# A graph network kernel whose middle stage is written out in a given instruction order, with three smaller moves in its edge passes

## The chip, the cores and the metric

The kernel runs on one core of a Trainium2 chip. The metric is the device time of one execution in microseconds (us). Everything is fp32.

## The reference, cut to what matters

Four graph layers follow one another on 100,000 nodes of 64 channels and 25,000 edges (sorted by their end `dst`); each is followed by `x = layernorm(x + layer(x))`.

```
L0: z = [x[dst], x[src], edge_attr];  agg = segsum(sigmoid(z Wf + bf) * softplus(z Ws + bs), dst);  relu(x + agg)
L1: attention over the edges of each row (8 heads of 8): softmax within the segment, segsum of xp * alpha
L2: relu((x - norm_in * segsum((x * norm_out)[src], dst)) W2' + b2)
L3: m = x W; mean, min, max, std of edge messages per dst; a linear map; then a GRU cell with x as its state
```

A node with no edge gets nothing from the sums. For such a node layers 2 and 3 are a fixed chain of small matrix products: layernorm, product with W2, relu, add, layernorm (the reciprocal root as an Ln and an Exp), three gates, layernorm.

## The kernel before, in words

The program has these stages in order of time; engines are synchronised by semaphores alone, and each engine works its instructions strictly in the order written.

1. **Sort** of the edges' keys on VectorE, up to about 300 us, overlapped with the first pass.
2. **First pass** `la(i)`, 17 rounds of three chunks (`W = 3`) of 512 edges: the messages of layer 0, written to `M`. GpSimd gathers the node rows with indirect DMAs (`edge_ends`). In the same rounds a dense part (`d1_centre` and what follows it) does relu, add and layernorm of layer 0 for all nodes, in two halves of 125 x 1600 elements a round, and writes them to `T`.
3. **Between the passes** GpSimd gathers edge ids with `dst_rows(i)`: 12 indirect DMAs a round, for the first `DFIRST = 5` rounds of layer 1. Then it waits until `M` is complete.
4. **L0** `l0(i)`, 17 rounds: 12 gathers from `M` (`messages`) and 12 scatters into `T` (`rows_new`) a round.
5. **L1** `l1(i)`, 17 rounds: 24 gathers from `T` a round (`gathers1`), and from the round in which `dst_rows(5)` is due also its 12 gathers of ids. The new rows go to `H1`.
6. **Kept rows**: after the last gather from `T`, the rows of `H1` are loaded into six tiles (`kept_rows_in`, on SyncE's queue) and scattered into `T` by GpSimd (`kept_rows_out`), 49 chunks of 4 scatters. All other engines wait for the last of them.
7. **Merged stage** `tail(i)`, 25 rounds: four groups of 1000 nodes (`DW = 4`) go through layers 2 and 3 as nodes without edges, beside two chunks of layer 2's edge work (`L2W = 2`). The groups form two pairs, (0, 1) and (2, 3). Both pairs use the same two pairs of PSUM banks, `dps = by_pair(ps[2], ps[3])`, and the same work tiles, so pair B starts when pair A is through. A group's chain on TensorE is z, h, c3, v3, gr, gz, gh, gi, c4, v4, out: z and out are four 128x128 transposes each, the other nine are products of 128x128 by 128x512. Between two of them stand one or more steps on ScalarE (relu, sq3, ln3, r3, r, zg, n, sq4, ln4, r4) and VectorE (y3, x3, q, a, nx, unx, y4, x4). The rows of a group are normalised first (`rows_mean`, `rows_square`, `rows_var`, `rows_rstd`, `rows_norm`). The edge work is pack, z, norm/nout, center, sq, var, ln, rstd, x2, msg, agg, aggn, h, relu, y3, out.
8. **L3** `l3(r)`: layer 3 for the edges, already written out in a fixed order of single steps (class `Plan`).

The merged stage is a hardware loop (`over_rounds`): a first round, a loop whose waits compare with a register's value, and a last round. Its order is by pairs, for example on ScalarE:

```
l2_pack(i); dense_layer2(i, PAIR_A); dense_gates(i, PAIR_A)
l2_rows_in(i); dense_new(i, PAIR_A); rows_square(i, PAIR_B)
l2_square(i); dense_norm(i, PAIR_A); l2_rstd(i)
rows_rstd(i, PAIR_B); dense_rows_out(i, PAIR_A)
dense_layer2(i, PAIR_B); dense_gates(i, PAIR_B)
...
```

`dense_new` ends with a load of the table set for Ln and Exp; the load for the sigmoid is put in by the compiler.

Of the kernel before, what the change touches and what calls it, by code (L numbers as in the profile page):

```python
# [41 lines left out]
ALU = mybir.AluOpType  # L42
# [18 lines left out]
DFIRST = 5  # L61
# [12 lines left out]
PAIR_A, PAIR_B = (0, 1), (2, 3)  # L74
# [75 lines left out]
def gnn_kernel(nc, x, src, dst, ea128, ea4, node_vec, Wf, bf, Ws, bs, W1, a_src, a_dst, W2, b2,  # L150
               W3, We, be, Wpre, bpre, Wpost, bpost, Wih, bih, Whh, bhh,
               k_mats, k_idx, k_sign, out, T, X3, H1, H3, EC, KD, MK, CN):
    with ExitStack() as ctx:
# [198 lines left out]
        class Pass:  # L352
            def __init__(self, name, pe, act, dve, queues=("gst", "sst", "mk", "gat", "sca"), width=W):
# [10 lines left out]
                  ("z", "ea", ("ea4", "src", "xd"), "sabs", "exps", "log", "gate", "out"),  # L364
# [38 lines left out]
        def kept_total(b):  # L403
            return 64 * len([c for c in EDGE_CHUNKS if c % KB == b])
        L2 = Pass("l2", ("z", "norm", "center", "var", "h", "out"),
                  ("pack", "z", "nout", "sq", "ln", "rstd", "relu", "out"),
                  ("fsel", "srcf", "x2", "msg", "agg", "aggn", "y3"), ("mk", "gat"), L2W)
# [41 lines left out]
        def paired(*names):  # L449
            return [(name, g) for pair in (PAIR_A, PAIR_B) for name in names for g in pair]  # L450

        R_act = Steps(sem("s_dn_ract"), paired("square", "ln", "rstd"))
        R_dve = Steps(sem("s_dn_rdve"), paired("sum", "mean", "centered", "sumsq", "norm"))
# [3 lines left out]
        D_pe = Steps(sem("s_dn_pe"), paired("z", "h", "c3", "v3", "gr", "gz", "gh", "gi", "c4", "v4", "out"))  # L457
        D_act = Steps(sem("s_dn_act"), paired("z", "relu", "sq3", "ln3", "r3", "r", "zg", "n",
                                              "sq4", "ln4", "r4", "out"))
        D_dve = Steps(sem("s_dn_dve"), paired("y3", "x3", "q", "a", "nx", "unx", "y4", "x4"))  # L460
# [150 lines left out]
        def _(sp):  # L611
# [71 lines left out]
            dense1_out(1)  # L683
# [26 lines left out]
            for i in range(2, ROUNDS):  # L710
                if i + 1 < ROUNDS:
                    la_in(i + 1)
                    dense1_in(i + 1)
                la_out(i)
                dense1_out(i)
# [59 lines left out]
            def dense_in(i, pair):  # L775
                for g in pair:
                    after(R_dve, i - 1, "centered", g)
                    sp.dma_start(dn[0:DP, g, :, :], dense_rows(i, g, T)).then_inc(dn_sem[g], 16)

            def dense_out(i, pair):  # L780
                for g in pair:
                    after(D_act, i, "out", g)
                    sp.dma_start(dense_rows(i, g, out), do[g][0:DP, :, :]).then_inc(do_sem[g], 16)

            def l2_in(i):
                for g in G2:
                    after(L2.dve, i - 1, "agg", g)
                    sp.dma_start(mk[:, g, 0:CH], RW[R_NEXT, bass.ds(chunk2(i, g) * CH, CH)].partition_broadcast(P)).then_inc(L2.mk[g], 16)
                for g in G2:
                    after(L2.dve, i - 1, "aggn", g)  # L790
                    sp.dma_start(nin2[g][U, :], RW[R_NIN, bass.ds(chunk2(i, g) * CH, CH)].partition_broadcast(C)).then_inc(cn_sem[g], 16)

            def l2_out(i):
                for g in G2:
                    after(L2.act, i, "out", g)
# [3 lines left out]
            def tail(i, more=True):  # L799
                if more:  # L800
                    dense_in(i + 1, PAIR_A)
                dense_out(i, PAIR_A)
                if more:
                    dense_in(i + 1, PAIR_B)
                    l2_in(i + 1)
                dense_out(i, PAIR_B)
                l2_out(i)
            dense_in(0, PAIR_A)
            dense_in(0, PAIR_B)
            l2_in(0)  # L810
            over_rounds(sp, tail, DROUNDS - 1)
            tail(DROUNDS - 1, more=False)
# [74 lines left out]
        def _(pool):  # L887
# [136 lines left out]
            for i in range(ROUNDS2):  # L1024
                for g in G2:
                    c = chunk2(i, g)
                    if i:
                        pool.wait_ge(L2.act.sem, L2.act.at(i - 1, "pack", g))
                        pool.wait_ge(L2.pe.sem, L2.pe.at(i - 1, "norm", g))
                        pool.wait_ge(L2.dve.sem, L2.dve.at(i - 1, "srcf", g))  # L1030
                    for t in range(4):
                        gather_all(gat[:, g, t, 0:TW], T, index(I_DSTC, c, t), L2.gat[g])
                        gather_all(gat[:, g, t, TW:2 * TW], T, index(I_SRCD, c, t), L2.gat[g])
# [40 lines left out]
        def _(dve):  # L1074
# [21 lines left out]
            for S in (LA.dve, L0.dve, L1.dve, L2.dve, D_dve, R_dve):  # L1096
# [6 lines left out]
            def d1_centre(i, h):  # L1103
                dve.wait_ge(s_d1l[h], 16 * i)
                if i > 1:
                    dve.wait_ge(s_d1o[h], 16 * i - 16)
                stt(d1_dve.done("y"), d1o_h[h], d1x_h[h], 0.0, d1x_h[h], ALU.max, ALU.add)
                after_(d1_dve, i, "y", h)
                dve.reduce_sum(d1_sums(0, h), d1o_h[h], AX_X).then_inc(d1_dve.done("sum"), 1)  # L1109
# [4 lines left out]
                tt(d1_dve.done("centered"), d1o_h[h], d1o_h[h], per_row(d1_sums(0, h)), ALU.subtract)  # L1114

            def la(i):
                L = LA
                for g in G:
# [1514 lines left out]
```

## Time and profile before

| | |
|---|---|
| time, median of 3 runs (lowest to highest) | 4617.93 us (4613.6 to 4622.03) |
| the profiled execution | 4617.23 us, its span 4615.4 us |
| busy share: TensorE, VectorE, ScalarE, GpSimd | 57%, 57%, 49%, 54% |
| first pass, L0, L1 (start to start, us) | about 172 to 733, to 1272, to 2017 |
| kept rows, merged stage, L3 | 2017 to 2272, to about 3960, to 4615 |

An idle engine costs nothing where another sets the pace, so the shares are to be read by stage. Times in the rows are counted from the span's start.

### The profile page before, as it was taken

How to read it: one execution, taken by the hardware profiler on the slowest of the kernel's cores; microseconds unless marked ns; L12 is line 12 of the kernel's file. 1: busy time of each engine (PE TensorE's matmuls, PEld its weight loads, DVE VectorE, ACT ScalarE, POOL GpSimd, SP SyncE). 2: the span in 40 equal slices, each digit the busy share in tenths (PEclk: the TensorE clock that was granted, in tenths of full speed). 3: DMA queues.
4: the chain of work that ended last, by engine and by line, in shares of the span. 5: the costliest groups of instructions: out<-in, count | busy, mean ns of one | idle time of the engine just before them, and what ended most of it. 6: DMA issues, size and time to landing. Idle time of an engine off the chain costs nothing.

```text
span 4615.4 us, 43836 instructions
## 1 busy us (share of the span) xinstructions
PE 2615.0 (57%) x7625; PEld 1185.4 (26%) x7625; DVE 2632.8 (57%) x4035; ACT 2250.2 (49%) x4035; POOL 2509.5 (54%) x2386
## 2 busy tenths in 40 slices
PE   0334444545522222220177877787778778699997
PEld 0223222112211111110033333333333333233332
DVE  7677775332346655640065556565555655488785
ACT  0245553222223222220077776776677767476674
POOL 7778864777767777757622212221221221477773
PEclk9866665555555555555599999999999999799998
DMA  5245443222222121122222222222222121455541
GB/s 70 78 148 177 172 148 101 63 66 59 61 44 51 36 50 36 46 53 51 53 55 63 56 61 58 56 62 60 61 53 64 53 68 43 112 149 150 149 147 56
DMA packets 360126, 362.71 MB, mean 79 GB/s; under 512 B 229255, under 2 KB 246368, under 8 KB 359902
## 3 DMA queue, kind: packets, MB, share of 16 engines
q1 hardware_dynamic: 265610, 289.02, 20.6%
q0 software_dynamic: 75584, 72.08, 7.5%
q10 hardware_dynamic: 18836, 0.60, 0.3%
q8 instruction: 28, 0.46, 0.0%
q14 instruction: 68, 0.56, 0.0%
HBM read 261.57 MB, written 107.16 MB: 80 GB/s over the span
## 4 chain that ended last, share of the span: by engine, by line
PE 40%; DVE 18%; issue 14%; POOL 13%; ACT 10%; DMA 3%; ACTq 1%; DVEq 1%; SPq 0%; POOLq 0%
PE ps L1762 29%; PE ps L2011 6%; POOL T L920 5%; POOL gat L911 3%; ACT ksign L2141 3%; POOL eca L911 3%; DVE sc L1094 3%; PE ps L1780 3%; DVE ksign L1082 2%; DVE d1s L1109 1%; DVE d1o L1091 1%; DVE d1s L1138 1%; ACT pk L2141 1%; DVE lists L1082 1%; PE ps L1961 1%
## 5 line engine op out<-in xcount | busy, mean ns | idle before, releaser
L911 POOL DMA_INDIRECT gat<-T,idx x596 | 598.7, 1005 | 1267.8 <-PE ps L1961 1065.9
L1786 PE MATMUL ps<-mats,ksign 64*128 64x64 f32 (+1 forms) x540 | 85.9, 305 | 734.2 <-DVE ksign L1082 734.2
L1082 DVE TENSOR_TENSOR ksign<-ps,ksign 128x512 f32<-128x512 f32 (+1 forms) x208 | 141.9, 689 | 609.5 <-ACT ksign L2141 608.4
L1762 PE MATMUL ps<-ksign,mats 128*128 128x512 f32 (+1 forms) x636 | 390.6, 724 | 152.5 <-DVE ksign L1091 99.3
L911 POOL DMA_INDIRECT sc<-in_x,idxo x288 | 325.0, 1129 | 90.1 <-issue 85.4
L1780 PE MATMUL ps<-mats,pk 128*128 128x128 f32 x536 | 120.4, 389 | 445.0 <-DVE pk L1082 242.4
L2141 ACT ACTIVATE ksign<-ps 128x512 f32<-128x512 f32 (+1 forms) x276 | 164.4, 596 | 352.6 <-PE ps L1762 287.6
L920 POOL DMA_INDIRECT out<-ot,idx x196 | 210.7, 1075 | 125.0 <-issue 57.6
L1786 PEld LDWEIGHTS ps<-mats,ksign 64*128 64x128 f32 (+1 forms) x540 | 63.4, 185 | 819.5 <-issue 615.3
L915 POOL DMA_INDIRECT d1x<-X,idx x196 | 236.8, 1208 | 67.0 <-issue 55.5
L911 POOL DMA_INDIRECT eca<-M,idx x196 | 188.9, 964 | 126.3 <-issue 66.4
L911 POOL DMA_INDIRECT idxo<-in_dst,idx x196 | 220.3, 1124 | 59.7 <-issue 59.4
L1762 PE MATMUL ps<-ksign,dg 128*128 128x512 f32 x428 | 221.2, 598 | 52.8 <-DVE ksign L1082 52.8
L920 POOL DMA_INDIRECT T<-ot,idx x196 | 205.6, 1049 | 73.2 <-issue 54.0
L920 POOL DMA_INDIRECT T<-eca,idx x196 | 193.5, 987 | 87.3 <-issue 58.2
L1762 PE MATMUL ps<-sf,mats 128*128 128x512 f32 (+1 forms) x368 | 227.3, 704 | 3.7 <-DVE sf L1091 0.4
L911 POOL DMA_INDIRECT gat<-T,idxo x196 | 196.8, 1004 | 59.8 <-issue 59.5
L1082 DVE TENSOR_TENSOR ksign<-ksign 128x512 f32<-128x512 f32 (+1 forms) x185 | 125.1, 691 | 177.4 <-ACT ksign L2141 176.9
L1780 PEld LDWEIGHTS ps<-mats,pk 128*128 128x128 f32 x536 | 90.0, 200 | 466.7 <-issue 464.7
L1762 PEld LDWEIGHTS ps<-ksign,mats 128*128 128x128 f32 (+1 forms) x636 | 110.2, 198 | 383.8 <-issue 327.9
L1762 PE MATMUL ps<-lists,dg 128*128 128x512 f32 x400 | 204.2, 592 | 0.0
L1477 DVE TENSOR_REDUCE d1s<-dn 128x8 f32<-128x512 f32 x100 | 63.6, 676 | 233.4 <-DMA dn<-T 233.4
(463 smaller groups left out, 7382.9 us busy)
## 6 DMA issues: line engine op xcount, KB each, us to landing
mk<-MK SPq DMA_DIRECT2D x102, 256.0 KB, 3.4
T<-d1o SPq DMA_DIRECT2D x32, 805.7 KB
dn<-T SPq DMA_DIRECT2D x100, 257.8 KB
d1x<-in_x SPq DMA_DIRECT2D x32, 781.2 KB
out<-sc SPq DMA_DIRECT2D x100, 250.0 KB
M<-dn SPq DMA_DIRECT2D x51, 266.0 KB, 10.1
mk<-RW SPq DMA_DIRECT2D x50, 256.0 KB, 3.9
sc<-EAT SPq DMA_DIRECT2D x25, 512.0 KB
```

What stands on the lines that cost most here:

```text
L911: pool.indirect_dma_start(out=dest, out_offset=None, in_=table, in_offset=bass.IndirectOffsetOnAxis(ap=index, axis=0)).then_inc(done, 16)
L915: pool.indirect_dma_start(out=dest, out_offset=None, in_=table, in_offset=bass.IndirectOffsetOnAxis(ap=index, axis=0), bounds_check=bound, ...
L920: pool.indirect_dma_start(out=table, out_offset=bass.IndirectOffsetOnAxis(ap=index, axis=0), in_=source, in_offset=None, bounds_check=node ...
L1082: dve.tensor_tensor(out_, a, b, op).then_inc(done, 1)
L1091: dve.scalar_tensor_tensor(out=out_, in0=a, scalar=s, in1=b, op0=op0, op1=op1).then_inc(done, 1)
L1094: dve.tensor_tensor_scan(out=out_, data0=d0, data1=d1, initial=initial, op0=op0, op1=op1).then_inc(done, 1)
L1477: dve.reduce_sum(ds[:, g, 0, :], dn[:, g, :, 0:C], AX_X).then_inc(R_dve.done("sum"), 1)
L1762: m = pe.matmul(dest, lhsT, rhs, start=(k == 0), stop=(k == len(parts) - 1))
L1780: m = pe.transpose(dest[:, blk[t]], a, ident)
L1786: m = pe.transpose(dest[:, rows * t:rows * (t + 1)], a[0:rows, blk[t]], ident[0:rows, 0:rows])
L2011: return pe.matmul(dest, lhsT, rhs, start=first, stop=final)
L2141: act.activation(*args, **kw).then_inc(name_done, 1)
```

## The change

- **Merged stage.** The four programs (SyncE, VectorE, TensorE, ScalarE) list single steps in one given order, under `Plan` semaphore counts, and all rounds are written out (`for i in range(-1, DROUNDS)`, each step skipped outside 0 to 24). No arithmetic step is added or taken away; waits have constants in place of registers. Some buffer waits change: a group's z waits for the other pair's x4 in place of its out, and c3 for that out.
- **Ids.** `DFIRST` 5 to 9.
- **Kept rows.** The six first `kept_rows_in` are issued after round 13 of `l1` in place of round 15.
- **First pass.** `d1_norm` and `d1_rstd` of a round move to the start of the next, `d1_centre(i, 0)` ahead of the three `core` steps, the nine copies `ea4`, `src`, `xd` behind `gate`, and `y` is written to `d1r`.

```diff
-DFIRST = 5
+DFIRST = 9
+KEPT_AT = ROUNDS - 3
...
-            over_rounds(sp, l1, ROUNDS - 1)
+            over_rounds(sp, l1, KEPT_AT)
             for g in G:
-                sp.wait_ge(h1_sem[g], 16 * (ROUNDS - 1))
+                sp.wait_ge(h1_sem[g], 16 * KEPT_AT)
             for c in EDGE_CHUNKS[:KB]:
                 kept_rows_in(c)
+            for i in range(KEPT_AT, ROUNDS - 1):
+                l1(i)
             l1_out(ROUNDS - 1)
...
             def la(i):
                 L = LA
+                if i > 1:
+                    d1_norm(i - 1)
                 for g in G:
                     after_(L.act, i, "sabs", g)
...
+                if i:
+                    d1_centre(i, 0)
                 for g in G:
                     after_(L.act, i, "log", g)
...
-            over_rounds(pe, tail, DROUNDS - 1)
-            tail(DROUNDS - 1)
+            for i in range(-1, DROUNDS):
+                tail(i)
```

TensorE's new order in a round (d = dense step of a group, e = edge step of a chunk):

```
d z0 z1 h0 h1 | e norm1 | d c3_0 c3_1 v3_0 | e z1 | d v3_1 | e norm0 | d gz0 gr0 | e z0 | d gr1 gz1 gh0 gh1 gi0 gi1
e center0 center1 | d c4_0 | e var0 | d c4_1 v4_0 v4_1 out0 | e var1 | d out1
d z2 z3 h2 h3 c3_2 c3_3 v3_2 v3_3 gr2 gz3 gr3 gz2 gh2 gh3 gi2 gi3 | e h1 h0 | d c4_2 c4_3 v4_2 v4_3 | e out1 | d out2 | e out0 | d out3
```

ScalarE's, with `T` for the load of the Ln/Exp set and `rows` for steps of the normalisation of groups ahead:

```
z0 z1 relu0 relu1 pack0 sq3_0 pack1 sq3_1 ln3_0 r3_0 ln3_1 r3_1 nout1 r0 ez0 r1 ez1 zg0 zg1 rows.square3 nout0 n0 n1
esq0 T esq1 sq4_0 eln0 rows.square2 sq4_1 rows.ln3 ln4_0 rows.rstd3 r4_0 ln4_1 rows.ln2 r4_1 erstd0 rows.rstd2 eln1 erstd1
z2 z3 out1 relu2 out0 relu3 sq3_2 sq3_3 ln3_2 r3_2 ln3_3 r3_3 r2 zg3 r3 zg2 n2 n3 rows.square1' T erelu0 rows.square0' erelu1
sq4_2 sq4_3 ln4_2 rows.ln0' r4_2 ln4_3 eout1 r4_3 rows.ln1' rows.rstd0' rows.rstd1' eout0 out2 out3
```

## Rows read from the trace of the kernel before

**Rows 1.** Busy us (count) per engine in three stretches, then clock, DMA share, GB/s.

```profile
300.00:620.00 320.00, 142.50 (x485) 91.59 (x483) 243.89 (x211) 167.47 (x361) 257.81 (x205) 0.66 0.49 171
...
3000.00:3100.00 100.00, 80.04 (x227) 35.34 (x228) 61.55 (x104) 71.50 (x122) 16.06 (x16) 0.95 0.23 65
4200.00:4300.00 100.00, 94.68 (x294) 35.75 (x293) 82.33 (x108) 70.38 (x106) 79.58 (x68) 1.00 0.50 146
```

**Rows 2.** Chain of work that ended last, first and last of 25 gate blocks.

```profile
2306.63 6.88 PE ps L1762 x16
...
3902.01 6.88 PE ps L1762 x16
```

**Rows 3.** Timeline, second half of a merged round: start, length, instruction [idle before].

```profile
2885.01 1.10 PE L1762 MATMUL ps<-sf,mats 128*128 128x512 f32 x2
...
2886.14 0.60 ACT L2141 ACTIVATE ksign<-ps 128x512 f32<-128x512 f32 x1 [0.19 <-PE ps L1762]
...
2886.88 1.10 PE L1762 MATMUL ps<-ksign,mats 128*128 128x512 f32 x2
...
2890.20 0.69 DVE L1082 TENSOR_TENSOR ksign<-ps,ksign 128x512 f32<-128x512 f32 x1 [2.23 <-ACT ksign L2141]
...
2891.04 0.63 PE L1786 MATMUL ps<-mats,ksign 128*128 128x128 f32 x4 [1.33 <-DVE ksign L1082]
...
2892.96 1.12 PE L1780 MATMUL ps<-mats,pk 128*128 128x128 f32 x8 [0.69 <-ACT sc L2141]
...
2894.21 0.62 ACT L2141 ACTIVATE ksign<-ps 128x512 f32<-128x512 f32 x1
```

**Rows 4.** Timeline, end of the first half of a merged round.

```profile
2846.80 1.15 ACT L2141 ACTIVATE pk<-z 128x512 f32<-128x512 f32 x2
...
2848.72 1.55 PE L1762 MATMUL ps<-d1x,mats 128*128 128x512 f32 x2 [3.00 <-ACT d1x L2141]
...
2861.54 1.94 PE L1780 MATMUL ps<-mats,pk 128*128 128x128 f32 x8 [2.15 <-ACT sc L2141]
```

**Rows 5.** Groups of ScalarE over 24 merged rounds: count, busy us, mean ns, idle before.

```profile
L2141 ACT ACT_TABLE_LOAD x49 | 62.9, 1283 | 0.9
```

**Rows 6.** SyncE's queue in L1: one mask load per round.

```profile
1437.45 5.99 SPq L704 DMA_DIRECT2D mk<-MK  x3
...
1474.94 5.99 SPq L704 DMA_DIRECT2D mk<-MK  x3
...
1519.21 5.99 SPq L704 DMA_DIRECT2D mk<-MK  x3
...
1567.14 5.99 SPq L704 DMA_DIRECT2D mk<-MK  x3
```

**Rows 7.** GpSimd between the passes; the first row is the id gathers' group.

```profile
L911 POOL DMA_INDIRECT idxo<-in_dst,idx x196: 943/947/2381, 579.1 to 1977.5; - x196
...
672.20 0.95 POOL L911 DMA_INDIRECT idxo<-in_dst,idx  x1 [0.30 <-issue]
732.98 1.99 POOL L911 DMA_INDIRECT eca<-M,idx  x1 [59.83 <-DMA M<-dn]
...
777.90 1.01 POOL L920 DMA_INDIRECT T<-ot,idx  x1 [5.86 <-ACT ot L2141]
```

**Rows 8.** Timeline of the first pass, TensorE's first product of two rounds.

```profile
421.99 2.04 PE L1762 MATMUL ps<-z,w_fs_z 128*128 128x512 f32 x2 [6.11 <-ACT ear L2141]
...
453.63 2.05 PE L1762 MATMUL ps<-z,w_fs_z 128*128 128x512 f32 x2 [6.56 <-ACT ear L2141]
```

**Rows 9.** SyncE's queue and GpSimd around the kept rows.

```profile
2013.28 4.00 SPq L739 DMA_DIRECT2D eca<-H  x6
2046.16 1.52 SPq L750 DMA_DIRECT2D H<-ot  x3
...
2016.78 1.01 POOL L920 DMA_INDIRECT T<-eca,idx  x1 [26.86 <-DMA eca<-H]
...
2051.07 0.97 POOL L920 DMA_INDIRECT T<-eca,idx  x1 [1.27 <-DMA eca<-H]
```

More of the change, by code:

```diff
@@ L1475, in rows_mean, with rows_sum @@
+            def rows_sum(i, g):
+                if step(i):
                     dve.wait_ge(dn_sem[g], 16 * (i + 1))
[L1476 to L1484 removed]
@@ L1486, in rows_var @@
[L1486 to L1495 removed]
+                    wait(R_dve, "norm", g, i - 1)
@@ L1947, in dense_rows_out, with step @@
[L1947 to L1959 removed]
+            def step(i):
+                return 0 <= i < DROUNDS
@@ L1960, in l2_rows_in, with l2_z, l2_norm @@
+            def l2_z(i, g):
+                if step(i):
+                    wait(L2_act, "pack", g, i)
+                    wait(L2_act, "relu", g, i - 1)
+                    turn(ps[g][0], [pk2[g][:, t, :] for t in range(4)], L2_pe.done(("z", g), i))
+            def l2_norm(i, g):
+                if step(i):
+                    wait(L2_dve, "msg", g, i - 1)
+                    wait(L2_act, "out", g, i - 1)
+                    pe.wait_ge(l2_gat[g], 128 * (i + 1))
                     for t in range(4):
@@ new lines, in wait, with wait_turn, tables, rows_square @@
+            def wait(plan, name, g, i):
+                plan.after(act.wait_ge, (name, g), i)
+            def wait_turn(plan, name, g, i):
+                j, k = turn_before(i, g)
+                plan.after(act.wait_ge, (name, k), j)
+            def tables(i):
+                if step(i):
+                    act.preload_act_table_set(LN_EXP)
+            def rows_square(i, g):
+                if step(i):
+                    wait(R_dve, "centered", g, i)
+                    wait_turn(D_pe, "z", g, i)
+                    run(R_act.done(("square", g), i), dpkr[g], dzr[g], ACT.Square)
@@ new lines, in rows_ln, with rows_rstd @@
+            def rows_ln(i, g):
+                if step(i):
+                    wait(R_dve, "sumsq", g, i)
+                    run(R_act.done(("ln", g), i), ds[:, g, 2, :], ds[:, g, 1, :], ACT.Ln, scale=1.0 / C, bias=eps_col[:, :])
+            def rows_rstd(i, g):
+                if step(i):
+                    wait(R_act, "ln", g, i)
+                    wait(R_dve, "norm", g, i - 1)
+                    run(R_act.done(("rstd", g), i), ds[:, g, 3, :], ds[:, g, 2, :], ACT.Exp, scale=-0.5)
@@ new lines, in dense_z, with dense_relu @@
+            def dense_z(i, g):
+                if step(i):
+                    wait(D_pe, "z", g, i)
+                    wait_turn(D_dve, "x4", g, i)
+                    wait_turn(D_pe, "out", g, i)
+                    run(D_act.done(("z", g), i), wd[g][3][:, :], dps[g][0][:, :], ACT.Copy)
+            def dense_relu(i, g):
+                if step(i):
+                    wait(D_pe, "h", g, i)
+                    run(D_act.done(("relu", g), i), wd[g][4][:, :], dps[g][0][:, :], ACT.Relu, bias=b2_col[:, :])
```

956 lines of the change are left out of this document (561 added, 395 removed), and 19 rows, old and new, of tables (D_act, D_dve, D_pe).

## The prediction

> **What bounds the kernel now.** I first cut the span into stretches of 100 us and read which engine is full in each, then the waits inside one round of each stage that the change touches. L1 is paced by GpSimd once its rounds hold 36 indirect DMAs: the mask loads, one a round, stand 37.5 us apart while a round has only its 24 gathers, and 47.9 us apart with the 12 id gathers; the round between took 44.3 [rows 6]. The merged stage is paced by no full engine: TensorE is busy 80 of 100 us, ScalarE 72, VectorE 62, GpSimd 16, where L3, written out in single steps already, has TensorE at 95 of 100 [rows 1]. What paces it is a chain of dependent steps: the first and the last gate block lie 24 rounds apart, (3902.01 - 2306.63) / 24 = 66.47 us a round [rows 2]. Pair B's z starts at 2861.54 [rows 4] and the next pair A's at 2892.96 [rows 3], so B's half takes 31.4 us and A's 35.1, A's being the one with most of the edge work threaded in. The reader is to see in rows 3 the price of each hand-over, and in rows 4 where A's half loses time.
>
> **Prices of the chain** [rows 3]. TensorE product to the ScalarE step that reads it: 2886.14 - 2885.01 = 1.13 us. ScalarE to TensorE: 2886.88 - 2886.14 = 0.74; I take the same for ScalarE to VectorE, VectorE to ScalarE. VectorE to TensorE: 2891.04 - 2890.20 = 0.84. Products behind one another on a full-speed TensorE follow at 0.86 (the block of 8 gate products, 6.88, [rows 2]); a set of four transposes takes about 0.56 (half of 1.12) and is read 0.85 after its start. Steps behind one another on ScalarE or VectorE follow at about 0.6, and at 0.72 (0.69 and a little) where the second needs the first.
>
> **Merged stage, first half.** I walk the new order with these prices from z0 = 0. z on ScalarE 0.85 and 1.45; h 1.6, 2.45; relu 2.7, 3.6; y3 3.5, 4.4; c3 4.4, 5.2; sq3 5.5 and 6.7 (a pack copy stands ahead of the second); v3 6.2, 7.7; ln3, r3, ln3, r3 at 7.4, 8.1, 8.8, 9.5; x3 8.8, 10.25. The gates run from 9.7 without a gap, one set of transposes among them: gi0 15.4, gi1 16.25; a 16.5, 17.4; n 17.3, 18.1. Then nx, unx, y4 of group 0 come first: y4 at 19.4 and 21.6; c4 20.3, 22.4; sq4 21.4, 23.5; v4 23.3, 24.3; r4 25.35 and 26.85, with five small steps between; x4 26.1, 27.6; out 26.9, 28.4. The next z is free at 29.0 but needs the norm of group 2, whose rstd is behind r4: 29.7. Against 35.1 this is 5.4 less. Where it comes from: before, var stands ahead of c4 on TensorE, and the two squares of rows stand ahead of the edge squares on ScalarE, so TensorE sits idle 3.00 us until 2848.72 and then runs at half clock (a pair of instructions 1.55 instead of 1.10) [rows 3, 4]; the new order issues an edge square before the table load and c4_0 before var. The other part is the hand-over between pairs: before, z waits for out on ScalarE, x4 at 2890.20 to z on ScalarE at 2894.21, 4.0 us [rows 3]; now z follows out on TensorE, 2.9.
>
> **Second half.** From z2 = 0: h 1.6, 2.5; relu 2.7 and 3.9 (the two outs of the other pair fill the room, and c3, that now waits for them, is later than both); c3 4.4, 5.55; v3 6.4, 7.4; r3 8.25, 9.6; two scans of 1.3 us stand ahead of x3 on VectorE but are done by then: x3 9.1, 10.4; the gates take gr2, gz3, gr3, gz2, so the second waits for x3_3: gi 15.5, 16.4; n 17.4, 18.2; the edge products h fill TensorE until 21.5; c4 21.6, 22.5. On ScalarE relu of the edges waits for these products and sq4_2 stands behind it: 23.4; r4 26.2, 28.0; the last x4 28.7, out 29.6, next z 30.4. That is 1.0 less than 31.4.
>
> **Clock.** In the stretch above the granted clock is 0.95 of full, and both slow starts of TensorE in a round follow idle time, 3.00 us at 2848.72 and 2.15 us at 2861.54 [rows 1, 4]. The first goes with its wait. The second stands at the seam of the halves, where the new order leaves gaps of 1.8 and 0.7 us; I keep half of its price, some 0.9 us. Round: 29.7 + 30.4 + 0.9 = 61.0. Gain 25 x (66.47 - 61.0) = 137. Bounds: if every step comes as walked and the clock stays full, less a little slack my rounding put in, 58.5 (-199); if both slow starts stay and two unforeseen waits of a step each come in, 64.5 (-49).
>
> **Waits for data in the new order.** GpSimd's gathers for the next round need srcf, now behind y4 and a sum, at about 22.5; 16 gathers at 1.25 end at 43 of 61, and pack of the next round comes at 65: hidden, with 20 us of cover. SyncE's queue waits in the order of the steps' ends; rows are fetched half a round ahead.
>
> **Ids.** DFIRST takes 12 gathers out of four rounds of L1: 4 x (47.9 - 37.5) = 41.6 [rows 6]. They go, 48 in all, into GpSimd's wait of 59.83 us for `M` [rows 7]. There the 60 id gathers from 579.1 to 673.2 took 1.57 each, beside the first pass's traffic; an undisturbed one takes 1.25 (0.95 and 0.30). All 108 at 1.57 would end at 749, messages(0) would start 16 us late, and what is late next is the first scatter, 777.90, which follows messages(0) by way of L0's first round. At 1.25 for the 48 it is 733: no cost. All of it is in the path of L0, which GpSimd paces.
>
> **First pass.** A round takes 453.63 - 421.99 = 31.6 us, and TensorE waits 6.5 of it for ScalarE, which is behind the dense tail [rows 8]. VectorE's own work is 243.89 / 320 of it, 24.1 [rows 1], and the rest is waits for ScalarE. By the new order I make the round 28.7: rstd waits for the last sum and still holds norm up, gate stands behind square of half 0. 14 rounds x 2.9 = 41, so the pass would end near 692. GpSimd does not follow: to 692 at 1.57 it has done 72 of 108, the other 36 at 1.25 end at 737. So messages(0) comes at 737 in place of 733. I take +3 us for the start of L0, bounds -6 (the first scatter as early as its chain allows) and +14 (the pass no shorter). Ids and pass together -38.6. The gain in the first pass itself buys nothing but quiet for the id gathers.
>
> **Kept rows.** GpSimd waits 26.86 us for the first load, until 2016.78 [rows 9]. With the loads done, 24 scatters start at about 1991. But chunk 6 and later are loaded behind `l1_out(16)` in SyncE's queue, at 2046.16, and their first scatter at 2051.07 waited only 1.27 us [rows 9]. The wait moves from ahead of the 24 scatters to behind them. Gain 1.3 us, bounds 0 and 3.
>
> **Sum.** Against 4617.2 us of the profiled execution (median of the runs 4617.9, 0.7 more): +3 - 41.6 - 1.3 - 137 = -177, 4440 us; by the median 4441.
>
> **A rule beside the rows.** The loop's end shows no stall here: before the z of a new round TensorE is idle 0.69 us, ended by ScalarE [rows 3]. The Trainium skill (Runtime: NRT & Kernel Launch, Instruction fetch mechanics) says that a taken branch can force a fetch before the engine goes on, which speaks for writing out; by it the change could gain at most that idle time, some 17 us over 25 rounds, and the trace gives nothing.
>
> **Rivals.**
> - *The tables.* The new order puts a Square of rows between the gates and n, with the sigmoid's set loaded. Before, 49 loads by the compiler stand in 24 rounds, two a round [rows 5]. If Square is not in that set, two more loads of 1.28 us lie in A's chain: 63.6 us a round, 4506. For it: no Square ran there before. Against it: Copies do, without a load. The Trainium skill (ScalarE: Activation LUTs, Table sets: the hidden batching unit) has cheap functions in every set; by it no load comes.
> - *The chain does better*: under 59.3 us a round, total under 4398. The floor is ScalarE's work, 0.715 x 66.5 = 47.6.
> - *Clock and small waits*: 62.5 to 66 us, 4478 to 4566. In-order engines stand behind one late step, as sq4_2 behind the edge relu above.
> - *Merged stage gains nothing*, only L1: 4578.
> - *Slower*: the written-out program feeds its engines too slowly. It must cost over 38.6 + 1.3 + 9 us, some 2.0 a round above 66.47: at 68.4, 4626. Against it: L3, written out, keeps TensorE at 94.68 of 100 with more instructions [rows 1].
>
> **Chances.** Forecast (59.3 to 62.5 a round) 0.55, better 0.17, tables 0.08, clock and waits 0.13, L1 alone 0.04, slower 0.02, balanced 0.01. A change of 0.2% is about what a measurement can tell from none. Faster 0.97, same 0.01, slower 0.02. Range for 8 in 10: 4375 to 4515.
>
> **What the profile would show.** Gate blocks 61 us apart; no 3 us idle before var; 4 table loads a round; nine mask loads 37.5 us apart in L1; GpSimd without its 60 us wait, messages(0) near 737; a wait of some 26 us before the scatter of chunk 6; first pass rounds near 29. I am wrong first if a step stands behind another that I took to be early: each such wait counts 25 times.

## The result and the profile after

The changed kernel takes 4345.2 us (median of 4 runs, 4340.5 to 4348.2) against 4617.0 for the kernel before (4613.6 to 4622.0): a ratio of 0.941, 95% interval 0.9393 to 0.9426, 272 us. The forecast was 4441, its range 4375 to 4515. The direction was right; the time lies 30 us below the range. The profiled execution has a span of 4338.7 us. In one of the experiments below (z waiting for the other pair's out) one of the four executions took 6042 us and the other three 4386 to 4390; nothing here shows why, and that time is left out of its ratio.

Busy time in three stretches (columns as in [rows 1]), after:

```profile
300.00:620.00 320.00, 143.08 (x480) 91.45 (x480) 245.03 (x214) 164.06 (x362) 256.93 (x208) 0.67 0.49 174
3000.00:3100.00 100.00, 87.49 (x264) 39.15 (x264) 71.13 (x116) 81.53 (x138) 30.92 (x32) 1.00 0.29 76
2400.00:3600.00 1200.00, 1048.10 (x3209) 468.80 (x3208) 854.38 (x1394) 983.88 (x1687) 324.16 (x340) 1.00 0.26 70
```

and the last of these stretches before the change:

```profile
2400.00:3600.00 1200.00, 953.35 (x2740) 432.39 (x2740) 711.59 (x1190) 849.31 (x1442) 287.67 (x288) 0.92 0.22 59
```

In the first pass the busy times are as they were. In the merged stage the granted clock (the share of TensorE's full speed that it was allowed) rose from 0.92 to 1.00, and in the same 1200 us TensorE ran 17% more instructions while being busy 10% longer. The chain of work, first and last of 25 gate blocks, after:

```profile
2270.83 5.17 PE ps L1868 x12
...
3636.98 5.17 PE ps L1868 x12
```

(3636.98 - 2270.83) / 24 = 56.9 us a round, where [rows 2] give 66.47 and the forecast had 61.0. 25 x 9.55 = 239 us of the 272 come from here.

The 66.47 is a mean of two kinds of rounds. Here are two neighbouring rounds of the kernel before, each cut from the first of the edges' products h to the next such product, with the granted clock as the third number from the end; all 24 rounds alternate like this (65.1 to 65.4 and 67.6 to 68.0 us):

```profile
2814.72:2882.69 67.97, 54.37 (x154) 24.56 (x153) 39.45 (x67) 47.17 (x81) 16.06 (x16) 0.90 0.22 58
2882.69:2947.82 65.13, 51.36 (x154) 23.43 (x153) 39.45 (x67) 47.12 (x81) 16.06 (x16) 0.95 0.23 60
```

The first product var of the second of them follows a stop as long as the one in [rows 4], and is not slow behind it:

```profile
2915.82 1.10 PE L1762 MATMUL ps<-d1x,mats 128*128 128x512 f32 x2 [3.00 <-ACT d1x L2141]
```

After the change 23 of the 24 rounds take 56.7 to 56.9 us and one 58.5.

The seam between the second half of one round and the first of the next, after. The columns are start, length, instruction and the idle time ahead of it; this answers to [rows 3]:

```profile
2824.11 0.29 ACT L2317 ACTIVATE d1s<-d1s,eps_col 128x8 f32<-128x8 f32 x1
2824.30 0.62 ACT L2317 ACTIVATE ksign<-ksign 128x512 f32<-128x512 f32 x1
...
2824.95 0.69 DVE L1118 TENSOR_TENSOR ksign<-ps,ksign 128x512 f32<-128x512 f32 x1 [1.81 <-ACT ksign L2317]
...
2825.70 0.66 PE L1892 MATMUL ps<-mats,ksign 128*128 128x128 f32 x4 [0.92 <-DVE ksign L1118]
...
2826.54 0.69 DVE L1118 TENSOR_TENSOR sf<-ps,sf 128x512 f32<-128x512 f32 x1 [0.30 <-ACT sf L2317]
...
2827.88 1.25 PE L1886 MATMUL ps<-mats,pk 128*128 128x128 f32 x8
...
2828.58 0.60 ACT L2317 ACTIVATE ksign<-ps 128x512 f32<-128x512 f32 x1
```

From x4 of the first group (2824.95) to z on ScalarE (2828.58) it is 3.6 us, 4.0 before. On TensorE z follows this x4 by 2.9 us (2827.88), and by 2.8 before (2892.96 - 2890.20). The second group's x4 (2826.54), which ends the half, is now 1.6 us behind the first. Two things are to be seen beside that. A step of rows on ScalarE (128x8) is recorded with 0.29 us, and the next step starts 0.19 us after it. And TensorE starts 0.06 us after the VectorE step it waits for has ended (2824.95 + 0.69 = 2825.64), VectorE 0.03 after ScalarE (2824.30 + 0.62 = 2824.92). Before, this row of ScalarE stood ahead of x4:

```profile
2889.46 0.62 ACT L2141 ACTIVATE ksign<-ksign 128x512 f32<-128x512 f32 x1
```

It ends at 2890.08 and x4 starts at 2890.20, 0.12 later; x4 ends at 2890.89 and out starts at 2891.04, 0.15 later [rows 3]. These two hand-overs became 0.1 us cheaper each, and a round's chain has many of their kind.

Groups of ScalarE between two gate blocks 23 rounds apart, after:

```profile
L2317 ACT ACT_TABLE_LOAD x47 | 60.3, 1283 | 0.9
L2523 ACT ACT_TABLE_LOAD x46 | 59.0, 1283 | 0.8
```

93 loads of function tables in 23 rounds are four a round. The Squares of rows between the gates and n brought none.

SyncE's mask loads in L1, GpSimd between the passes and at the kept rows, after (for [rows 6, 7, 9]):

```profile
1594.34 5.99 SPq L736 DMA_DIRECT2D mk<-MK  x3
1631.89 5.99 SPq L736 DMA_DIRECT2D mk<-MK  x3
1676.27 5.99 SPq L736 DMA_DIRECT2D mk<-MK  x3
```

```profile
749.87 0.94 POOL L948 DMA_INDIRECT eca<-M,idx  x1 [0.30 <-issue]
...
787.02 1.01 POOL L957 DMA_INDIRECT T<-ot,idx  x1 [7.11 <-ACT ot L2317]
...
2016.48 0.97 POOL L957 DMA_INDIRECT T<-eca,idx  x1 [25.14 <-DMA eca<-H]
```

L1's rounds keep their 37.5 us until 1631.89 and take 44.4 only there. The wait of some 25 us stands behind the 24 scatters. The first message gather is at 749.87, 16.9 us later than before, the first scatter 9.1 later, and L1's first mask load at 1333.64 in place of 1326.25, 7.4 later.

### The profile page after: what moved, and what is told of

Read it like the earlier page. It is cut to its first block, busy times and chain, and to the rows that moved or that the text cites. A ratio compares the mean times of both kernels' runs of the same rounds, so it can differ in the third digit from the quotient of the medians.

```text
span 4338.7 us, 35848 instructions
## 1 busy us (share of the span) xinstructions
PE 2537.0 (58%) x7625; PEld 1144.3 (26%) x7625; DVE 2654.2 (61%) x4035; ACT 2232.9 (51%) x4035; POOL 2494.6 (57%) x2386
## 4 chain that ended last, share of the span: by engine, by line
PE 36%; POOL 16%; issue 15%; DVE 13%; ACT 6%; DMA 2%; DVEq 1%; ACTq 0%; SPq 0%; POOLq 0%
PE ps L1868 24%; PE ps L2187 6%; POOL T L957 5%; DVE sc L1130 4%; POOL eca L948 4%; POOL idxo L948 3%; POOL gat L948 2%; PE ps L1886 2%; PE ps L1892 2%; DVE ksign L1118 2%; ACT ksign L2317 2%; POOL sc L948 1%; DVE sf L1118 1%; PE ps L2095 1%; ACT pk L2317 1%
## 5 line engine op out<-in xcount | busy, mean ns | idle before, releaser
L948 POOL DMA_INDIRECT gat<-T,idx x596 | 584.9, 981 | 1093.5 <-DVE idx L1127 872.3
L1886 PE MATMUL ps<-mats,pk 128*128 128x128 f32 x536 | 96.2, 321 | 344.3 <-DVE pk L1118 238.4
L957 POOL DMA_INDIRECT out<-ot,idx x196 | 207.9, 1061 | 123.6 <-issue 56.7
L1868 PE MATMUL ps<-sf,mats 128*128 128x512 f32 (+1 forms) x368 | 228.2, 706 | 33.3 <-DVE sf L1127 30.3
L957 POOL DMA_INDIRECT T<-eca,idx x196 | 193.3, 986 | 86.6 <-issue 58.2
L2317 ACT ACTIVATE sf<-sf 128x512 f32<-128x512 f32 (+1 forms) x176 | 110.1, 626 | 168.9 <-DVE sf L1122 166.6
L2317 ACT ACTIVATE z<-ps 128x512 f32<-128x512 f32 (+1 forms) x102 | 58.8, 591 | 247.9 <-PE ps L1886 151.0
```

The source lines that it names most:

```text
L948: pool.indirect_dma_start(out=dest, out_offset=None, in_=table, in_offset=bass.IndirectOffsetOnAxis(ap=index, axis=0)).then_inc(done, 16)
L957: pool.indirect_dma_start(out=table, out_offset=bass.IndirectOffsetOnAxis(ap=index, axis=0), in_=source, in_offset=None, bounds_check=node ...
L1868: m = pe.matmul(dest, lhsT, rhs, start=(k == 0), stop=(k == len(parts) - 1))
L1886: m = pe.transpose(dest[:, blk[t]], a, ident)
L2317: act.activation(*args, **kw).then_inc(name_done, 1)
```

## The experiments

All times are medians of 4 runs, each group measured beside the kernel before on the same chip (4614 to 4619 us). The numbers in brackets are the 95% interval of the ratio to it. Round lengths come from the first and the last edge product h of groups of rounds in each trace, the clock from the stretch 2400 to 3600.

**The two parts alone.** The first kernel has the merged stage of the change and everything else as before, the second the reverse.

```diff
-DFIRST = 9
-KEPT_AT = ROUNDS - 3
+DFIRST = 5
+KEPT_AT = ROUNDS - 1
...
-("z", "ea", "sabs", "exps", "log", "gate", ("ea4", "src", "xd"), "out")
+("z", "ea", ("ea4", "src", "xd"), "sabs", "exps", "log", "gate", "out")
```

> The kernel before with the merged stage of the kernel after alone: ids for five rounds, kept rows after round 15, first pass as before. If the parts add up, it keeps the whole gain of the merged stage, 25 x (66.47 - 56.87) = 240 us: 4617 - 240 = 4377, a merged round of 56.9. The rival is that the parts lean on one another, for example that the stage after it gains from an earlier start of its transfers: then this run and the one with the other three parts alone would not add up to 272, by more than 5 us.

> The kernel before with ids for nine rounds, early kept rows and the shifted first pass, and its old merged stage. By the two profiles the merged stage starts 34.9 us earlier (2236.94 against 2271.89): 4582, and a merged round of 66.5 as before. If the parts lean on one another, off that by more than 5 us.

Measured: 4379.0 (ratio 0.9471 to 0.9503) and 4573.7 (0.9888 to 0.9922). The merged stage is worth 238 us, the rest 43; together 281, where the change has 272. The 9 us too many are more than the 5 that the expectations allow, though each time is known only to some 8 us. The second kernel's trace shows where they can come from: its merged stage has the old code, but the rounds of 68 us come every third time in place of every second, so that a mean round takes 66.15 us, 0.4 less than before.

**Written out, in the old order; and c4 ahead of var, in the old loop.** With c4 the two squares of rows move behind sq4 on ScalarE; the cut shows TensorE's part.

```diff
-            over_rounds(pe, tail, DROUNDS - 1)
+            for i in range(DROUNDS - 1):
+                tail(i)
```

> The kernel before, the merged stage in its old order but written out in all rounds, with constants in the waits. Theory 1 (the order alone makes the gain): a merged round of 66.0 to 66.5, total 4605 to 4617. Theory 2 (the loop and its register waits held every hand-over up a little, and that is what my walk had priced in): a round 2 to 4 us shorter, 62.5 to 64.5, total 4517 to 4567.

```diff
-                l2_var(i)
-                dense_norm(i, PAIR_A)
+                dense_norm(i, PAIR_A, l2_var)
```

> The kernel before with one move in the merged stage: on TensorE the two c4 go ahead of the edge chunks' var, and on ScalarE the two squares of rows go behind sq4. By the theory on record the idle 3.00 us ahead of var go and with them the slow clock after it: 3 to 5 us of a round, 4492 to 4542, a round of 61.5 to 63.5. If the chain is held elsewhere and the squares of rows are merely late next (the norm of the other pair hangs on them), 0 to 1 us a round, 4592 to 4617.

Measured: 4576.4 (0.9896 to 0.9929) and 4583.3 (0.9914 to 0.9947). Both rounds are 64.86 us ((3776.57 - 2349.71) / 22 and (3774.61 - 2347.65) / 22), both clocks 0.95. All theories missed, the two outcomes lying between them. That two edits with nothing in common gave the same round and the same clock was the hint that the clock has a price of its own. One round of the kernel written out:

```profile
2868.62:2933.47 64.85, 51.23 (x153) 23.27 (x152) 39.07 (x67) 46.84 (x81) 15.54 (x16) 0.95 0.23 61
```

All 24 are like it. Against the rounds of the kernel before with the same clock (65.13) the loop costs 0.3 us a round, some 7 us in all. The other 1.4 us a round are the slow products at the round's first z (1.62 us before, 1.12 now) and at var, which every second round had before and none has now, although the stop ahead of var is still there (3.07 us).

**The two together.** The same two edits in one kernel.

> The two single edits of the kernel before together: written out without loops (alone 40.5 us faster) and c4 ahead of var (alone 33.6 us faster). Theory 1 (the clock): both removed the same slow stretch, the one at var and c4 in every second round, so that together they give little more than one: 4565 to 4577 us. Theory 2 (loop and order are costs of their own): they add, 4543 us.

Measured: 4660.2, ratio 1.008 to 1.0114: 43 us slower than the kernel before, although each edit alone made it faster; both theories missed. Its round is (3787.09 - 2353.77) / 21 = 68.25 us. Its merged stretch, and TensorE in one half round:

```profile
2400.00:3600.00 1200.00, 977.63 (x2666) 442.48 (x2664) 689.48 (x1163) 821.18 (x1404) 263.93 (x272) 0.89 0.23 59
```

```profile
2932.43 1.10 PE L1764 MATMUL ps<-sf,mats 128*128 128x512 f32 x2 [2.55 <-DVE sf L1092]
2933.36 1.68 PE L1764 MATMUL ps<-sx,mats 128*128 128x512 f32 x2
2934.84 1.91 PE L1764 MATMUL ps<-d1x,mats 128*128 128x512 f32 x2
...
2944.97 1.94 PE L1782 MATMUL ps<-mats,pk 128*128 128x128 f32 x8 [2.11 <-DVE pk L1083]
2946.83 2.05 PE L1764 MATMUL ps<-ksign,w_bd 128*128 128x512 f32 x2
2948.67 1.92 PE L1764 MATMUL ps<-sf,w_bd 128*128 128x512 f32 x2
```

Products of 1.02 to 1.10 us take 1.7 to 2.05 behind a stop of 2.1 to 2.6 us: TensorE is at the lower of its two levels there (1.2 GHz) and at 2.4 elsewhere. How many such stretches a round has differs from order to order; nothing here foretells it.

**Every long stop filled.** Products that nothing reads keep TensorE at work in its stops: in the old order written out, and in the one with c4 first.

```diff
+            def filler(bank, n, plan=None, name=None, g=0, i=0):
+                if plan is not None:
+                    hold_after(plan, i, name, g)
+                for _ in range(n):
+                    product(bank[:, :], [(center, z2[0][:, :])])
...
                 l2_centre(i)
+                filler(ps[0][0], 3)
...
+                filler(dps[0][1], 2, D_act, "ln4", 0, i)
                 dense_rows_out(i, PAIR_A)
+                filler(dps[0][0], 2)
                 dense_rows_in(i, PAIR_B)
                 dense_layer2(i, PAIR_B)
+                filler(dps[2][0], 2, D_act, "ln3", 2, i)
...
+                filler(dps[2][1], 1, D_act, "ln4", 2, i)
                 dense_rows_out(i, PAIR_B)
```

> The old order written out (4576.4 us, 64.9 us a round, granted clock 0.945 over the merged rounds), with products that nothing reads in all its long stops: three ahead of var, two ahead of the out products of groups 0 and 1, two ahead of z of groups 2 and 3, two ahead of the gates of groups 2 and 3, one ahead of the out products of groups 2 and 3: 250 products more. Theory 1 (the clock is a cost of its own): the clock goes to 0.99 or 1.00, and the round to the old order's length at full clock, 64.9 x 0.945 = 61.3 us at best; with some of the products in the way 61.5 to 63: 4490 to 4530 us. Theory 2 (slow products lie mostly off the path that sets the round): the clock rises and the time stays, 4565 to 4600 us.

> The same with c4 ahead of var (4660.2 us, 68.3 us a round, clock 0.885), two products in the stop ahead of c4 in place of three ahead of var. Theory 1: at full clock this order is a little shorter than the old one, 68.3 x 0.885 = 60.4 us a round at best: 4465 to 4510 us, 150 to 195 us faster than without the products, and no slower than the run beside it. Theory 2: the time follows the order and not the clock, 4640 to 4680 us.

Measured: 4534.1 (0.9806 to 0.9839), 42 us faster than the same kernel without the 250 extra products, and 4511.1 (0.9755 to 0.9788), 149 us faster with 225 more. The old order with stops filled, then c4 first with stops filled:

```profile
2400.00:3600.00 1200.00, 1105.17 (x3274) 483.03 (x3274) 744.47 (x1260) 891.65 (x1524) 294.86 (x304) 1.00 0.24 63
```

```profile
2400.00:3600.00 1200.00, 1098.31 (x3269) 483.59 (x3267) 754.62 (x1271) 898.45 (x1537) 294.85 (x304) 1.00 0.24 63
```

At a clock of 1.00 the rounds are (3795.11 - 2345.17) / 23 = 63.04 and (3779.23 - 2344.70) / 23 = 62.37 us. The times lie 4 and 1 us above the bands of theory 1 and far below those of theory 2: the clock is a cost of its own. c4 ahead of var took 1.6 us off the round in the loop, put 3.4 on it written out, and takes 0.7 off at full clock: the last is its order's worth, the rest the clock's. The estimates "at best" (61.3 and 60.4) were 1.7 to 2.0 too low.

**Single stops filled.** Two products in the stop ahead of var in the kernel with var back ahead of c4 (see below); one more ahead of out; and, in the old order, two ahead of out and two ahead of z.

> The kernel with layer 2's var products back ahead of c4 (4454.6 us), and in TensorE's stop of 2.46 us ahead of the first of them two products more, whose result nothing reads (they write a bank that var overwrites): 50 products more, every one of them extra work. Theory 1 (the clock): what that kernel lost to the changed one, 4.5 us a round, is 1.4 of waiting and 3.1 of two stretches at the lower clock level behind stops (var's products took 1.75 and 1.91 in place of 1.1 and 1.0 us; those at the start of the next half 1.87 and 2.04 in place of 1.26 and 1.13). With the stop filled the first stretch goes: 1.6 a round less, 4415 us; if the second goes with it, 4378 us. Theory 2 (the stop itself is the cost, and the slow products are only how the profile shows it): nothing is won and the products are in the way, 4455 to 4480 us.

> As the run before, with one product more in the stop of 1.15 us ahead of the first out product of groups 0 and 1. Theory 1 (the clock): both slow stretches go, 3.1 us a round: 4378 us, and a granted clock of 1.00 over the merged rounds in place of 0.94. Theory 2: 4455 to 4490 us.

> The kernel before, written out without its loops in its own order (4576.4 us), with two products that nothing reads ahead of the out products of groups 0 and 1 and two ahead of the z products of groups 2 and 3 (stops of 2.11 us each): 100 products more. Theory 1 (the clock): the slow stretch at the start of each second half (z and h took 1.94, 2.05 and 1.48 in place of 1.12, 1.10 and 1.02 us) goes, 2.2 us a round, up to the 3.2 that the clock of 0.95 stands for: 4500 to 4521 us. Theory 2: no gain, 4576 to 4600 us, the products in the way where a stop is shorter than they are.

Measured: 4395.5 (0.9509 to 0.954), 59 us faster with 50 useless products and a clock of 0.99, between the two times of theory 1; 4390.6 (0.9497 to 0.9529), hardly more won by the third, 13 us short of theory 1; and 4577.0 (0.9898 to 0.9931), nothing won, as theory 2 has it, at a clock of 0.97. The old order, once with no stop filled and once with two, at the start of var:

```profile
2966.53 1.10 PE L1764 MATMUL ps<-d1x,mats 128*128 128x512 f32 x2 [3.07 <-ACT d1x L2144]
```

```profile
2961.94 1.81 PE L1764 MATMUL ps<-d1x,mats 128*128 128x512 f32 x2 [3.07 <-ACT d1x L2151]
...
2974.67 1.19 PE L1782 MATMUL ps<-mats,pk 128*128 128x128 f32 x8 [0.43 <-DVE pk L1083]
```

The filled place is cured (z takes 1.19 us, 1.94 unfilled), but now the same stop of 3.07 us ahead of var, which had done no harm, is followed by a slow stretch. A stop's length alone does not tell whether the products behind it are slow, and here filling some stops moved the stretch to another.

The rounds of these kernels come in a few recurring lengths, each with its clock. Two of the kernel with one stop filled, and two of the old order with two stops filled:

```profile
2652.29:2710.77 58.48, 51.38 (x157) 22.99 (x156) 40.48 (x67) 46.35 (x80) 16.77 (x16) 1.00 0.26 69
2710.77:2770.95 60.18, 53.08 (x158) 23.59 (x156) 40.48 (x67) 46.42 (x80) 16.76 (x16) 0.97 0.26 69
```

```profile
2604.05:2671.06 67.01, 57.46 (x161) 25.48 (x161) 39.07 (x67) 46.95 (x81) 15.53 (x16) 0.92 0.23 60
2671.06:2734.10 63.04, 52.65 (x161) 23.28 (x160) 39.06 (x67) 46.84 (x81) 15.46 (x16) 1.00 0.25 63
```

The same instructions take 1.7 us longer at a clock of 0.97, and 4.0 at 0.92. At full clock the old order takes 63.04 us with four useless products a round as with ten, so the products themselves cost nothing there.

**Single moves undone in the changed kernel**: z waiting for the other pair's out on ScalarE again; var ahead of c4 again; both.

```diff
-                    wait_turn(D_dve, "x4", g, i)
+                    wait_turn(D_act, "out", g, i)
```

> The changed kernel, but at both places where a pair of dense groups hands over to the other, the other pair's z product waits again for ScalarE's out copy of this pair (as before the change) and no longer for VectorE's x4, and the two out copies stand ahead of z on ScalarE. Theory 1 (the order): the chain of a round grows by one out product and one ScalarE copy at each of the two seams, less what z had to wait for anyway: 1.2 us a seam at most, +1.2 to +2.4 a round, +30 to +60 us over 25 rounds, 4375 to 4405 us. Theory 2 (the clock): the longer stop ahead of z puts TensorE's products there back to the lower level (in the version written out in the old order the first products of z took 1.94 in place of 1.10 us), so that some four to eight products a round cost 0.84 more on top: +4 to +7 a round, 4445 to 4520 us, with a granted clock of 0.95 or less over the merged rounds in place of 1.00. Theory 3 (hidden): the chain at the seam runs through something else, and the time stays within 5 us of 4345.

```diff
-                dense_c4(i, 0)
                 l2_var(i, 0)
+                l2_var(i, 1)
+                dense_c4(i, 0)
                 dense_c4(i, 1)
```

> The changed kernel, but with layer 2's two var products back ahead of c4 on TensorE, and the squares and logarithms around them in the old order on ScalarE. Theory 1 (the order): c4 comes later by the wait of var 1 for its square, 1.4 us a round as its mirror image (c4 moved ahead in the kernel before) gave 33.6 us over 25 rounds: 4375 to 4385 us. Theory 2 (the gain of the old kernel's move was the clock's, one slow start in every second round that went): the stop ahead of var comes back, the products behind it run slower in some rounds, and the cost is 1.5 to 3 a round, 4385 to 4420, with the clock under 1.00. Theory 3: the ScalarE rows there have slack in the new order; within 5 us of 4345.

> The changed kernel with both tested moves undone at once, the hand-over between the pairs (alone 43 us) and var ahead of c4 (alone 109 us). Theory 1 (they add, each on its own part of the round): 4490 to 4505 us. Theory 2 (the clock's part of 109 depends on where the stops stand, so that the sum isn't given by the parts): outside 4475 to 4520, to either side, with a clock other than 0.945.

Measured: 4388.4 (0.9479 to 0.9517), +43 us, theory 1: 1.7 a round and clock 0.99. Its rounds at full clock take 58.2, so 1.3 of it is the hand-over and the rest clock. 4454.6 (0.9633 to 0.9665), +109 us, above both theories: 4.4 us a round for moving two products and the ScalarE steps around them, clock 0.95. With its stop filled this order takes 58.48 at full clock, 1.6 above the 56.9 of the change; the other 2.8 are clock. And 4478.0 (0.9685 to 0.9717), +133 where the parts add to 153, at a clock of 0.94: below theory 1's band and still inside the one that theory 2 excludes, so that it decides for neither; they add to within 20 us. TensorE in the second:

```profile
3125.46 1.88 PE L1868 MATMUL ps<-si,mats 128*128 128x512 f32 x4
3129.80 1.75 PE L1868 MATMUL ps<-d1x,mats 128*128 128x512 f32 x2 [2.46 <-ACT d1x L2317]
3131.33 1.91 PE L1868 MATMUL ps<-d1r,mats 128*128 128x512 f32 x2
3133.04 1.30 PE L1868 MATMUL ps<-sf,mats 128*128 128x512 f32 x2
```

Its stop is half a microsecond shorter than the one of the kernel before, but the products behind it are slow in most rounds (20 of 24 take over 61.2 us), and those at the next seam too.

**The ticks.** Before the change each wait of TensorE carries a semaphore increment of its own (`hold`); the new order's waits don't. They are put into the changed kernel, and taken out of the old order at full clock.

```diff
             def wait(plan, name, g, i):
                 plan.after(pe.wait_ge, (name, g), i)
+                pe.sem_inc(s_tick_pe, 1)
```

> The changed kernel with one semaphore increment by TensorE behind each of its waits in the merged stage, as before the change (about 80 a round; nobody waits on that semaphore). Theory 1 (the ticks lie in the chain): each of some 16 hand-overs to TensorE in a round's chain gets 0.10 us longer, 1.6 a round, 40 us: 4385 us; should longer stops also pull the clock down from 1.00, up to 4450. Theory 2 (a tick is done while the engine waits, the 0.10 has another cause): within 6 us of 4345.

> The old order at full clock, with every long stop filled (4534.1 us, 63.04 us a round), without the ticks behind TensorE's waits in the merged stage. Theory 1: 0.10 us at each of some 16 hand-overs to TensorE: 61.4 us a round, 4494 us. Theory 2: within 6 us of 4534.

Measured: 4370.6 (0.9457 to 0.9489), +25 us, and 4506.9 (0.9753 to 0.9785), -27 us. The rounds are (3694.61 - 2305.76) / 24 = 57.87 and (3774.17 - 2345.13) / 23 = 62.13: 1.0 and 0.9 us a round, and the same in both directions: the ticks lie in the chain, as theory 1 has it, but cost ten hand-overs' worth rather than sixteen.

**Kept rows and ids further.** Chunks 6 to 23 are loaded ahead of L1's last output rows; and, on top, eight rounds of ids in place of nine.

```diff
+            for g in G:
+                sp.wait_ge(h1_sem[g], 16 * (ROUNDS - 1))
+            for c in EDGE_CHUNKS[KB:24]:
+                kept_rows_in(c)
             l1_out(ROUNDS - 1)
-            for c in EDGE_CHUNKS[KB:]:
+            for c in EDGE_CHUNKS[24:]:
```

> The changed kernel, but the loads of kept chunks 6 to 23 are also issued ahead of layer 1's last output rows, as far as the tables they read are complete. Theory 1: GpSimd's wait of some 26 us behind the 24 scatters of the kept rows, in front of the merged stage, goes: about 4320 us. Theory 2: what ends that wait is the scatters' own way through the queues or the last rounds of layer 1, and the loads only come earlier: within 5 us of 4345. Theory 3: the earlier loads hold up the output rows of layer 1's last rounds on the same queue: up to 10 us slower.

> The kernel of e7 with ids of eight rounds in place of nine between the passes. Theory 1 (as measured from 5 to 9: each round of ids more puts the first pass's end off by what its 12 gathers take beyond what was idle, and saves 10.4 us in layer 1): the ninth round now costs the gathers behind 733 us, about 15 us of the 16.9 by which the messages came later, against 10.4 saved, so eight is faster by some 4 us: 4316 where e7 gives 4320. Theory 2: layer 0's start is set by the norm of the dense steps and not by the ids, so eight loses the 10.4 us: 4330.

Measured: 4317.6 (0.9333 to 0.9365), theory 1, 27.5 us faster than the change. And 4315.2 (0.9324 to 0.9356): by the runs not told apart from the one before it. In its trace the message gathers start at 730.12 without a gap in place of 749.87, and the merged stage 3.1 us earlier (2209.95 against 2213.00), near the 4 of theory 1. It is the fastest version here: 302 us below the kernel before, 30 below the change.

## Why the prediction was right or wrong, by its own steps

**The merged stage was mis-sized: 61.0 us a round forecast, 56.9 measured.** It was named rightly as the place of the gain, and as a chain of hand-overs. The 61.0 were 29.7 for the first half (from z of group 0 to z of group 2), 30.4 for the second and 0.9 for the clock. The runs divide the 9.6 us that were won as follows:

| kernel | clock | round, us | first half | second half |
|---|---|---|---|---|
| before, every other round | 0.90 | 68.0 | 36.6 | 31.4 |
| before, the rounds between | 0.95 | 65.1 | 34.0 | 31.1 |
| written out | 0.95 | 64.9 | 33.9 | 31.0 |
| and every stop filled | 1.00 | 63.0 | 33.8 | 29.2 |
| and without ticks | 1.00 | 62.1 | 33.3 | 28.8 |
| the new order | 1.00 | 56.9 | 27.7 | 29.2 |

The halves are read from one z on TensorE to the next. The last two rows, first the old order without ticks and then the change (whose z between these two, at 2827.88, is shown above):

```profile
2914.41 1.11 PE L1782 MATMUL ps<-mats,pk 128*128 128x128 f32 x8 [0.71 <-ACT sc L2158]
2947.69 1.26 PE L1782 MATMUL ps<-mats,pk 128*128 128x128 f32 x8 [0.21 <-DVE pk L1083]
2976.54 1.11 PE L1782 MATMUL ps<-mats,pk 128*128 128x128 f32 x8 [0.71 <-ACT sc L2158]
```

```profile
2798.71 1.09 PE L1886 MATMUL ps<-mats,pk 128*128 128x128 f32 x8
...
2855.57 1.09 PE L1886 MATMUL ps<-mats,pk 128*128 128x128 f32 x8
```

So of 9.6 us a round the clock is 3.2 (1.4 and 1.8), the loop 0.3, the ticks 0.9 and the order 5.2. All that the order gains lies in the first half (5.6); the second is 0.3 longer. The forecast's 5.4 for the first half is near that by luck in part, since it was to hold the end of the slow products at var as well. Its 1.0 for the second is not what came: that half went from 31.4 to 29.2, and by clock and ticks, not by the order.

What failed is the walk's length, 60.1 us for the two halves, and the clock term added to it:

- *The clock term.* The forecast kept 0.9 us for a second slow start. Hardly one is left (clock 1.00). It had also read both slow starts as parts of every round; the one behind 3.00 us of idle time comes in every second round only. The Trainium skill (TensorE: Matmul & The Clock Gate, HAM oscillation — how this bites in real kernels) prices throttled time at half its length. By it, as an estimate, (1 - 0.92) x 66.47 = 5.3 us; the runs show less, 3.2. Presumably some slow products lie off the path. My stretch of 100 us had 0.95 where the stage's mean was 0.92.
- *The prices of the chain.* They were read from rows of a kernel with ticks and with a loop, and carried into one without. TensorE's waits got 0.1 us shorter, which is 1.0 a round in the new order (shown by the run with ticks put back, 57.9). VectorE's waits for ScalarE fell from 0.12 to 0.03 where the loop was written out; the loop as a whole is worth 0.3 a round there.
- *The norm of group 2.* The walk had z free at 29.0 and held it to 29.7 for this norm. In the trace it ended before z could start (it runs from 2854.82 to 2855.51, z from 2855.57), 27.7 after z0: 0.7 of the error.
- *The rest*, some 1.2 us, is small at every step. Counted from z0 the walk had the gates at 9.7, v4 at 23.3, the two r4 at 25.35 and 26.85 and the last out at 28.4; the trace (z0 at 2827.88) has 9.1, 22.6, 24.4, 25.7 and 27.2. Small steps of rows stand between these r4, and were priced too high: a pair took 0.48 in the trace of before (at 2890.50). The second half took 29.2 where the walk had 30.4. This part is only argued from the rows.

The walk also counted a shorter hand-over between the pairs, 4.0 us before and 2.9 now, but took the first to z on ScalarE and the second to z on TensorE. To TensorE it is 2.8 and 2.9. Both of a round's hand-overs together win 1.3 us, by the run that undoes them. In these rows z follows the second x4, not the first, more closely: by 1.3 us in place of 2.2 (2826.54 to 2827.88; before, 2890.81 to 2892.96).

What I had not seen is that the *old* order at full clock takes 63.0, not 66.5.

**The "3 us idle before var".** It went, as said. But the reason given for its worth was incomplete. By order it is 0.7 us a round in the old kernel and 1.6 in the new; undoing the move in the new order costs 4.4, most of it clock, and filling that stop gives 59 of 109 us back.

**Writing out.** The forecast found nothing in the trace that the loop costs. Writing it out won 40 us. Some 7 of them are the loop's own, at an equal clock, and lie inside the bound of 17; the other 34 are the slow products that every second round had at z and var. The bound left the clock out.

**Tables.** The rival with two more loads fell, and the count came as forecast: four loads a round.

**Ids.** 41.6 us forecast. L1's first mask load is 7.4 us later than before, and the load of chunk 6 of the kept rows, at L1's end, 34.1 earlier (2013.66 against 2047.73), so L1 won 41.5. Right.

**First pass.** 28.7 us a round forecast, 31.0 measured. SyncE's first and last issue of the dense rows but one round, before and after:

```profile
293.41 2.02 SPq L675 DMA_DIRECT2D T<-d1o  x2
...
739.95 2.02 SPq L675 DMA_DIRECT2D T<-d1o  x2
```

```profile
289.13 2.01 SPq L708 DMA_DIRECT2D T<-d1o  x2
...
723.30 2.01 SPq L708 DMA_DIRECT2D T<-d1o  x2
```

446.54 / 14 = 31.9 and 434.17 / 14 = 31.0. The step that failed is a wait that I did not walk: `centered` now writes `d1o` and must wait until the rows before have been written out of it. After:

```profile
427.38 1.82 DVE L1118 TENSOR_TENSOR d1o<-d1r,d1s 125x1600 f32<-125x1600 f32 x1 [3.45 <-DMA T<-d1o]
```

That VectorE waits for this 39.9 us in 14 rounds, 2.9 a round, is in the rows; no run took it away. So 88 of the 108 gathers ran before the pass's last rows went out (I had 72), and all took 1.51 each on the mean. messages(0) came at 749.87 in place of my 737, and L1 started 7.4 us late where I had taken 3 (bounds -6 and +14).

**Kept rows.** 1.3 us forecast; the merged stage starts 34.95 us earlier (SyncE's first dense load at 2236.94 against 2271.89) and L1's end 34.1, so 0.9. The wait moved behind the 24 scatters, as said.

**GpSimd in the merged stage** waits for srcf, as forecast, and it stays hidden.

**The sum with the measured terms**: +7.4 - 41.5 - 0.9 - 239 = -274; the profiles' spans differ by 276.7.

**Rivals.** "The chain does better", under 59.3 us a round, is the case that came; I gave it 0.17, and my range began at 4375, 30 us above the result.

## What to carry to other kernels

Where TensorE waits in a chain, read its granted clock over the whole stage before pricing a move, and walk the *old* order too, at full clock. The difference between that walk and the trace is the clock's part. In this kernel it came and went with moves that had little to do with it, and a few useless products in the stops told what it was worth. Look at single rounds too: a mean can hide that every second round is a slow one. Prices of hand-overs belong to the way the waits are written; take them again when that changes. For each buffer that a step is moved onto, ask what still reads it.

## What the runs showed of the hardware that I had not expected

- The same code has rounds of a few recurring lengths, by clock: 65.1 and 68.0 us in turn at 0.95 and 0.90 before the change, 58.5 and 60.2 at 1.00 and 0.97 in another kernel.
- Two edits that won 40 and 34 us alone lost 43 together, at a granted clock of 0.89 against 0.95 for each. More work can be faster: 225 products that nothing reads took 149 us off.
- A stop of 3.00 us was followed by a pair of products of 1.10 us in one round and of 1.55 in the next of the same kernel, one of 3.07 us by 1.10 in one kernel and 1.81 in another, and one of 2.46 us by 1.75. Which stops lower the clock is left open.
- An increment of a semaphore by TensorE behind each wait costs 0.1 us at every hand-over that ends a stop, 25 us over the stage.
